# Layernorm factors of a fused transformer stack: one power each, with VectorE preparing mean and variance, under new per-engine orders

## The chip, the cores and the metric

The kernel runs on one core of one Trainium2 chip. The metric is the device time of one execution in microseconds (us), the median over repeated runs. A core has five engines that run side by side and meet only at semaphores: TensorE (PE in the profile; its weight loads are PEld), VectorE (DVE), ScalarE (ACT), GpSimd (POOL) and SyncE (SP), which here only issues transfers. Each engine takes its own instructions strictly in order, so an instruction that waits holds up all behind it on that engine.

## The reference

Input is x of 32 sequences, 256 tokens, 128 features, float32. Three blocks follow one another, each with a plain layernorm (no weights) in front and a residual around it:

```
x = x + 0.5 * ffn(ln(x))          # ffn(z) = (silu(z Wg) * (z Wu)) Wd, int8-like weights times 1/127, hidden 384
x = x + block(ln(x))              # block: a transformer block with its own norms, below
x = x + 0.5 * ffn(ln(x))          # same weights as the first

def ln(x):        return (x - mean) / sqrt(var + 1e-5)
def block(x):
    h = ln(x) * norm1_w + norm1_b           # a layernorm of what is already a layernorm
    q, k, v = h Wq, h Wk, h Wv              # 16 heads of 8, rotary embedding on q and k
    x = x + softmax(q k^T / sqrt(8) + mask) v Wo * ls1    # causal, window of 125 tokens
    h2 = ln(x) * norm2_w + norm2_b
    return x + (gelu(h2 W1 + b1) W2 + b2) * ls2           # 512 wide, exact gelu
```

So each token has four layernorm places, which the kernel calls `ffn1`, `attn`, `gelu` and `ffn2`. At `attn` two norms stand directly behind one another: one in front of the block, one inside it.

## The kernel before

The 8192 tokens are cut into 16 pieces of 512 tokens (two sequences each, "pairs" in the code, four tiles of 128 tokens). Every piece passes through the same 39 parts on TensorE and their companions on the other engines. The pieces are pipelined in software: five tables (`PE_ORDER`, `VE_ORDER`, `SC_ORDER`, `POOL_ORDER`, `SP_ORDER`) hold, for each engine, one round of parts as `(lag, name, ...)`. The function `walk` runs the rounds k = 0, 1, 2, ... and issues each part for piece k - lag if that piece exists. In the middle of the run every round does each part once, for different pieces; at both ends rounds are only partly filled. A table sets only the order on an engine; when something starts is settled by semaphores. A sixth table, `BANK`, says which PSUM bank a part of TensorE writes: X (four banks wide, for scores), O (for the products with V), and D0, D1, D2 for all else. Before a part may write its bank, TensorE waits until the last user's result has been read.

The parts that the argument needs, in the order in which one piece passes through them:

- `stat` (VectorE): `bn_stats` and `bn_aggr` give mean and variance of 512 tokens (4 columns of 128 partitions), into `mv`. `rs` (GpSimd): from these the factor `rstd` and the offset `shift` for each token. `lnx` (ScalarE): four activations that apply them. `lnT` (TensorE): four transposes. `lnh` (ScalarE): two copies out of PSUM. `lo` (GpSimd): what the first copy's rounding left over.
- `gate`, `up` (TensorE, three matmuls each, three chunks), `tanh` (ScalarE), `sg` and `mul` (VectorE), `down` (TensorE), `res` (VectorE): the feed-forward part, once as `ffn1` and once as `ffn2`.
- `qk` and `v` (TensorE), `rot` (VectorE) and `add` (GpSimd) for the rotary embedding, `vx` (ScalarE), then `blkq` and `blkk` (ScalarE). For each of the two sequences w: `max` in two units (TensorE) with `mx` (VectorE), `nm` (GpSimd), `nmT` (TensorE), `nmx` (ScalarE) for the row maxima, `main` in two units (TensorE, scores less maximum), `exp` (ScalarE, one for each unit), `pv` (TensorE), `norm` (VectorE). `pv` of a sequence waits for both of its `exp`.
- `uu` (GpSimd) writes the first norm's result, `wo` (TensorE), `u2` (VectorE), the norm `gelu`, `w1` (TensorE, four chunks), `gelu` (ScalarE, four), `w2` (TensorE), `x2` (VectorE), the norm `ffn2` and the second feed-forward part.

ScalarE holds one table of functions at a time. The program has a table load before the first of the four `gelu` of a round and one before the `exp` of sequence 1, unit 1 that follows them; each load stands behind the wait for the matmuls that feed it (`w1` chunk 0, and `main` of sequence 1, unit 1).

In the kernel before, GpSimd does all of `rs` (lines 331 to 361): minus the mean, variance plus epsilon, a power of -1/2 and a product; for `attn` the first norm's factor `by_u`, then what variance is left after it, plus epsilon, a second power, and two products, nine instructions that each wait for the one before.

Of the kernel before, what the change touches and what calls it, by code (L numbers as in the profile page):

```python
# [7 lines left out]
ACT = mybir.ActivationFunctionType  # L8
# [6 lines left out]
P = 128  # L15
# [37 lines left out]
def mask_widths(units, wide, edged):  # L53
# [12 lines left out]
    (3, "max", 1, 0), (4, "pv", 1), (1, "gate", "ffn1", 0), (1, "gate", "ffn1", 1), (3, "nmT", 0), (3, "max", 1, 1),  # L66
# [67 lines left out]
def build(nc, a):  # L134
    with ExitStack() as ctx:
# [21 lines left out]
        at = MASK_COLS  # L157
# [76 lines left out]
        rs_done = {b: count(f"rs_{b}", 8 if b == "attn" else 3) for b in LN}  # L234
# [591 lines left out]
```

## Time and profile before

| | us |
|---|---|
| median of 3 runs (range) | 837.11 (836.51 to 837.73) |
| the profiled execution's own time | 837.31 |
| its span, first to last instruction | 835.5 |

| engine | busy us | share of the span |
|---|---|---|
| PE | 746.0 | 89% |
| PEld | 635.9 | 76% |
| ACT | 541.8 | 65% |
| DVE | 502.3 | 60% |
| POOL | 458.5 | 55% |

The table is an average over a fill of about 150 us, some eleven full rounds, and an emptying of about 170 us. Starts in the timeline are read as follows: matmuls overlap in the pipeline, so the length of a part is the distance from its first start to the first start of the next part, not the time shown beside it. One line number serves several parts, so parts are told by their tiles: `D<-w,act` is `w2`, `D<-wdown,act` is `down`, `bx<-qT,kblk` is `main`, `bx<-kT,qblk` is `max`, `bo<-pT,...` is `pv`, `D<-ident,xn` is `lnT`, `D<-wqkv,full_attn` is `v`, `D<-hT_back,w` is `w1`, `nm<-bx` is `mx`.

### The profile page before, as it was taken

Reading aid. Unit: us, or ns where it says so; the run is one execution under the profiler, and the core shown is the slowest. Engines: PE = TensorE matmul, PEld = TensorE weight load, DVE = VectorE, ACT = ScalarE, POOL = GpSimd, SP = SyncE. Lnnn points to the kernel's source line nnn. Section 1 sums busy time; section 2 is a strip of 40 time slices with the busy share of each in tenths; the row PEclk is TensorE's granted clock in tenths of the full one; section 3 lists DMA queues with packets and bytes.
Section 4 is the critical chain, followed back from the end, with each engine's and each line's share of the span. In section 5 each row is a group of like instructions: output and inputs, shape, how many; then the busy total and the mean of one; then the engine's idle time right before and its main releaser. Section 6 shows DMA issues by size and latency. Waiting matters only on the chain.

```text
span 835.5 us, 29925 instructions
## 1 busy us (share of the span) xinstructions
PE 746.0 (89%) x12640; PEld 635.9 (76%) x12640; DVE 502.3 (60%) x1105; ACT 541.8 (65%) x944; POOL 458.5 (55%) x778
## 2 busy tenths in 40 slices
PE   1476889999999999999999999999999999898865
PEld 1355768888888878788888888788888888687753
DVE  4345665766577475767666575757666675654432
ACT  2145668677777676777677676776777775846432
POOL 4247565856656473856566464747566563735120
PEclk9777999999999999999999999999999999999997
DMA  4001000001010101010010101010010001010000
GB/s 138 13 1 27 11 19 16 14 14 29 8 34 4 40 2 40 3 28 16 11 32 7 37 2 40 3 40 3 13 29 9 22 5 26 3 28 3 14 13 13
DMA packets 55620, 16.86 MB, mean 20 GB/s; under 512 B 37696, under 2 KB 54976, under 8 KB 55488
## 3 DMA queue, kind: packets, MB, share of 16 engines
q1 hardware_dynamic: 55488, 14.95, 7.7%
q8 instruction: 101, 1.65, 0.9%
q14 instruction: 31, 0.25, 0.1%
HBM read 6.54 MB, written 4.19 MB: 13 GB/s over the span
## 4 chain that ended last, share of the span: by engine, by line
PE 73%; DVE 13%; ACT 7%; POOL 3%; issue 3%; DMA 0%; POOLq 0%; SPq 0%; DVEq 0%; ACTq 0%
PE bo L629 13%; PE D L559 10%; PE D L490 8%; PE bx L615 8%; PE D L650 7%; PE bx L587 6%; PE D L492 6%; PE D L491 5%; DVE nm L750 4%; DVE rden L756 3%; PE D L545 3%; DVE th L707 3%; PE bx L526 2%; ACT L479 2%; PE bx L610 2%
## 5 line engine op out<-in xcount | busy, mean ns | idle before, releaser
L750 DVE TENSOR_REDUCE nm<-bx 128x8 f32<-128x512 f32 (+4 forms) x160 | 145.4, 960 | 18.2 <-PE bx L587 12.0
L462 ACT ACTIVATE pT<-bx 128x1872 f32<-128x1872 f32 x64 | 111.6, 1743 | 55.6 <-PE bx L532 34.7
L629 PE MATMUL bo<-pT,vblk 128*32 128x156 f32 (+4 forms) x2048 | 98.6, 270 | 0.0
L559 PEld LDWEIGHTS D<-wdown,act 128*128 128x128 f32 x768 | 90.9, 195 | 9.2 <-DVE act L714 5.4
L559 PE MATMUL D<-wdown,act 128*128 128x128 f32 x768 | 94.3, 280 | 3.9 <-DVE act L714 3.9
L714 DVE TENSOR_TENSOR act<-th,D 128x512 f32<-128x512 f32 x96 | 65.4, 683 | 46.1 <-PE D L492 45.8
L629 PE MATMUL bo<-pT,fconst 128*32 128x156 f32 (+4 forms) x2048 | 93.0, 265 | 0.0
L707 DVE SCALAR_TENSOR_TENSOR th<-th,D 128x512 f32<-128x512 f32 x96 | 63.1, 680 | 48.7 <-ACT th L445 47.8
L445 ACT ACTIVATE th<-D 128x512 f32<-128x512 f32 x96 | 56.9, 595 | 44.7 <-PE D L492 42.8
L587 PE MATMUL bx<-kT,qblk 32*128 32x156 f32 (+3 forms) x2048 | 79.0, 292 | 3.6 <-DVE nm L750 3.6
L545 PE MATMUL D<-ident,xn 128*128 128x128 f32 x256 | 42.7, 293 | 36.1 <-ACT xn L418 34.7
L615 PE MATMUL bx<-qT,kblk 32*128 32x156 f32 (+4 forms) x2048 | 74.8, 283 | 0.0
L587 PEld LDWEIGHTS bx<-kT,qblk 32*128 32x128 f32 x2048 | 70.1, 190 | 5.6 <-DVE nm L750 4.0
L629 PEld LDWEIGHTS bo<-pT,vblk 128*32 128x32 f32 x2048 | 66.9, 138 | 5.6 <-issue 5.1
L384 POOL TENSOR_TENSOR rot<-rot,fconst 128x512 f32<-128x512 f32 x32 | 41.2, 1286 | 54.7 <-DVE rot L742 54.7
L364 POOL TENSOR_TENSOR hT_ffn<-full_ffn,hT_ffn 128x512 fp32r<-128x512 f32 x16 | 20.6, 1285 | 92.1 <-ACT hT_ffn L437 92.1
L615 PEld LDWEIGHTS bx<-qT,kblk 32*128 32x128 f32 x2048 | 66.6, 186 | 0.0
L545 PEld LDWEIGHTS D<-ident,xn 128*128 128x128 f32 x256 | 31.3, 149 | 43.8 <-issue 36.9
L756 DVE RECIPROCAL rden<-bo 128x256 f32<-128x256 f32 x32 | 56.1, 1753 | 13.1 <-PE bo L629 13.1
L650 PE MATMUL D<-w,act 128*128 128x128 f32 x512 | 61.4, 278 | 0.9 <-ACT act L479 0.9
L734 DVE TENSOR_TENSOR x<-x1b,D 128x512 f32<-128x512 f32 x16 | 11.0, 687 | 82.5 <-PE D L650 82.5
L650 PEld LDWEIGHTS D<-w,act 128*128 128x128 f32 x512 | 58.4, 192 | 1.9 <-ACT act L479 1.3
(134 smaller groups left out, 1765.0 us busy)
## 6 DMA issues: line engine op xcount, KB each, us to landing
x_in<-in_x SPq DMA_DIRECT2D x16, 256.0 KB, 3.4
vblk<-vn SPq DMA_DIRECT2D x256, 16.0 KB, 1.8
out_y<-x SPq DMA_DIRECT2D x16, 256.0 KB, 3.7
w<-in_w SPq DMA_DIRECT2D x2, 256.0 KB, 5.6
bconst<-in_bconst SPq DMA_DIRECT2D x1, 414.0 KB, 4.4
fconst<-in_fconst SPq DMA_DIRECT2D x1, 276.0 KB, 4.2
gate_i<-in_w_gate SPq DMA_DIRECT2D x1, 192.0 KB, 2.5
up_i<-in_w_up SPq DMA_DIRECT2D x1, 192.0 KB, 2.5
```

Of the source, the lines that this page charges most:

```text
L462: sc.activation(pT[w][:, :, at:at + wide], bxv[:, :, 0:wide], ACT.Exp, scale=HD ** -0.5).then_inc(exp_done.sem, 1)
L490: pe.matmul(to, still[0], moving[0], start=True, stop=False)
L545: mm = pe.transpose(to[:, t * P:(t + 1) * P], xn[SIDE[w]][:, t], ident[:])
L559: mm = pe.matmul(to[:, t * D:(t + 1) * D], act[SIDE[w]][:, n, t * P:(t + 1) * P], wdown[:, n], start=(n == 0), stop=(n == CH - 1))
L587: mm = pe.matmul(bxv[:, g, to:to + MAX_WIDE[b]], qblk[w][rows_of(g), b].rearrange("p j t -> p (j t)"), kT[par][rows_of(g), first:first + M ...
L615: mm = pe.matmul(bxv[:, g, to:to + n], kblk[w][rows_of(g), b].rearrange("p j t -> p (j t)"), qT[par][rows_of(g), w * T + b * BLK:w * T + b ...
L629: mm = pe.matmul(bo[rows_of(g), half * T + b * BLK:half * T + b * BLK + n], still, pT[w][:, g, at:at + n], start=(b == 0 and half == 0), s ...
L650: mm = pe.matmul(to[:, t * D:(t + 1) * D], act[BACK][:, n, t * P:(t + 1) * P], w2[:, n], start=(n == 0), stop=(n == CF - 1))
L707: ve.scalar_tensor_tensor(t, t, 1.0, bd[BANK["gate", w, c]][:], ALU.add, ALU.mult).then_inc(sg_done[w].sem, 1)
L714: ve.tensor_tensor(act[SIDE[w]][:, c], th[SIDE[w]][:, (CH * par + c) % 2], bd[BANK["up", w, c]][:], ALU.mult)\
L750: ins = ve.tensor_reduce(nm[w][:, run[0]:run[-1] + 1].rearrange("p b g -> p g b"), bxv[:, :, at:at + wide * len(run)].rearrange("p g (b c) ...
L756: ve.reciprocal(rden[:], bo[:, T:2 * T]).then_inc(rden_done.sem, 1)
```

## The change

The layernorm factors are computed in another way and split over two engines. VectorE, right behind `bn_aggr`, waits for its own result and writes minus the mean and variance plus epsilon into a new tile `lnv` (two instructions on 4 columns; three for `attn`). GpSimd then does one power and one product for each norm. For `attn` the two norms are taken together. With v the variance, the first factor is (v + eps)^-1/2, the variance left after it is v / (v + eps), and the second factor is (v / (v + eps) + eps)^-1/2; their product is (v + eps v + eps^2)^-1/2, which the code writes as (v + eps^2/(1+eps))^-1/2 times the constant (1+eps)^-1/2; the constant is folded into the weight `norm1` once at the start. The first norm's own factor `rstd_u`, which only `uu` needs, is a power at the start of `uu`. The constant tile `minus_one` goes. All five order tables, the lags in them and the bank table are new. The core of the diff:

```diff
+EPS_TWICE = EPS * EPS / (1 + EPS)
+TWICE = float(np.float32((1 + EPS) ** -0.5))
 PE_ORDER = (
-    (3, "max", 1, 0), (4, "pv", 1), (1, "gate", "ffn1", 0), (1, "gate", "ffn1", 1), (3, "nmT", 0), (3, "max", 1, 1),
+    (2, "max", 1, 1), (4, "w2"), (0, "lnT", "ffn1"), (1, "qk", 0), (3, "main", 1, 1), (1, "qk", 1), (1, "v"),
+    (0, "gate", "ffn1", 0), (3, "pv", 1), (0, "gate", "ffn1", 1), (4, "lnT", "ffn2"), (2, "main", 0, 0), (2, "nmT", 1),
...
 # GpSimd, part "rs"
-                    pool.wait_ge(mv_done[w].sem, mv_done[w].of(i))
+                    pool.wait_ge(lnv_done[w].sem, lnv_done[w].of(i))
                     pool.wait_ge(xn_done[w].sem, xn_done[w].of(i - 2))
-                    pool.wait_ge(rs.sem, rs.of(i - 1))
-                    pool.tensor_tensor(minus_mean[w][:], mean, minus_one[:], ALU.mult)
-                    pool.tensor_scalar(lnv[w][:, 0], var, EPS, None, ALU.add).then_inc(rs.sem, 1)
+                    pool.tensor_tensor(by[:], lnv[w][par][:, 0], mhalf[:], ALU.pow).then_inc(rs.sem, 1)
                     pool.wait_ge(rs.sem, rs.of(i, 1))
-                    if w != "attn":
-                        pool.tensor_tensor(by[:], lnv[w][:, 0], mhalf[:], ALU.pow).then_inc(rs.sem, 1)
...
-                    pool.tensor_tensor(off[:], minus_mean[w][:], lnr[par][:], ALU.mult).then_inc(rs.sem, 1)
+                    pool.tensor_tensor(off[:], lnv[w][par][:, 1], by[:], ALU.mult).then_inc(rs.sem, 1)
 # GpSimd, part "uu"
+                    pool.tensor_tensor(rstd_u[par][:], lnv["attn"][par][:, 2], mhalf[:], ALU.pow).then_inc(rs_u_done.sem, 1)
 # VectorE, part "stat", behind bn_aggr
+                    ve.wait_ge(mv_done[w].sem, mv_done[w].of(i))
+                    mean, var = mv[w][par][:, :, 0], mv[w][par][:, :, 1]
+                    ve.tensor_scalar(lnv[w][par][:, 1], mean, -1.0, None, ALU.mult)
+                    if w == "attn":
+                        ve.tensor_scalar(lnv[w][par][:, 2], var, EPS, None, ALU.add)
+                    ve.tensor_scalar(lnv[w][par][:, 0], var, EPS_TWICE if w == "attn" else EPS, None, ALU.add)\
+                        .then_inc(lnv_done[w].sem, 1)
```

Three places show what moved. The first is TensorE, from the end of `main` of sequence 1, unit 1 (its last matmuls, on 32 columns) to the first matmuls of `pv` of the same sequence. Before:

```order
L615 MATMUL bx<-qT,kblk 128x32 x4
L650 MATMUL D<-w,act 128x128 x16
L545 MATMUL D<-ident,xn 128x128 x4
L526 MATMUL bx<-bconst 128x508 x4
L587 MATMUL bx<-kT,qblk 128x64 x8
L587 MATMUL bx<-kT,qblk 128x96 x4
L587 MATMUL bx<-kT,qblk 128x128 x4
L587 MATMUL bx<-kT,qblk 128x156 x4
L629 MATMUL bo<-pT,vblk 32x156 x4
```

Now, in the same place (line numbers are those of the changed kernel, some 18 lower):

```order
L597 MATMUL bx<-qT,kblk 128x32 x4
L472 MATMUL D<-hT_attn,wqk 128x512
L473 MATMUL D<-hT_attn,wqk 128x512
L474 MATMUL D<-hT_attn,wqk 128x512
L556 MATMUL D<-wqkv,full_attn 128x128 x4
L472 MATMUL D<-hT_ffn,wgate 128x512
L473 MATMUL D<-hT_ffn,wgate 128x512
L474 MATMUL D<-hT_ffn,wgate 128x512
L611 MATMUL bo<-pT,vblk 32x156 x4
```

Between the scores and the product that needs their exponentials there stood `w2`, a `lnT` and a unit of `max`; now there stand one `qk`, `v` and one `gate`.

The second is VectorE, from `res` of the first feed-forward part (`x<-x_in,D`) to the row maxima of unit 0 of sequence 0 (`nm<-bx`). Before:

```order
L721 TENSOR_TENSOR x<-x_in,D 128x512
L690 BN_STATS stats_attn<-x 128x6 x4
L698 BN_AGGR mv_attn<-stats_attn 128x2 x4
L714 TENSOR_TENSOR act<-th,D 128x512
L690 BN_STATS stats_ffn<-x_in 128x6 x4
L698 BN_AGGR mv_ffn<-stats_ffn 128x2 x4
L750 TENSOR_REDUCE nm<-bx 128x4x2
L750 TENSOR_REDUCE nm<-bx 128x4 x3
```

Now:

```order
L711 TENSOR_TENSOR x<-x_in,D 128x512
L673 BN_STATS stats_attn<-x 128x6 x4
L681 BN_AGGR mv_attn<-stats_attn 128x2 x4
L685 TENSOR_SCALAR lnv_attn<-mv_attn 128x4
L687 TENSOR_SCALAR lnv_attn<-mv_attn 128x4
L688 TENSOR_SCALAR lnv_attn<-mv_attn 128x4
L740 TENSOR_REDUCE nm<-bx 128x4x2
L740 TENSOR_REDUCE nm<-bx 128x4 x3
```

A product and the statistics of the next piece left this stretch; the three small instructions came in. On TensorE, `max` of unit 0 and `pv` of sequence 0 now stand directly behind `down` of `ffn1`, and then `max` of unit 1, which waits for these row maxima.

The third is GpSimd, the factors of `attn`. Before:

```order
L339 TENSOR_TENSOR minus_mean_attn<-mv_attn,minus_one 128x4
L340 TENSOR_SCALAR lnv_attn<-mv_attn 128x4
L349 TENSOR_TENSOR rstd_u<-lnv_attn,mhalf 128x4
L351 TENSOR_TENSOR lnv_attn<-mv_attn,rstd_u 128x4
L353 TENSOR_TENSOR lnv_attn<-lnv_attn,rstd_u 128x4
L355 TENSOR_SCALAR lnv_attn<-lnv_attn 128x4
L357 TENSOR_TENSOR rstd_attn<-lnv_attn,mhalf 128x4
L359 TENSOR_TENSOR lnr<-rstd_attn,rstd_u 128x4
L361 TENSOR_TENSOR shift_attn<-minus_mean_attn,lnr 128x4
L364 TENSOR_TENSOR hT_back<-full_back,hT_back 128x512
```

Now, with the end of `uu` and the factors of `gelu` ahead of it:

```order
L351 TENSOR_TENSOR rstd_u<-lnv_attn,mhalf 128x4
L353 TENSOR_TENSOR x1b<-x,b2l 128x128 x4
L356 TENSOR_SCALAR u<-x,mv_attn,rstd_u 128x128 x4
L341 TENSOR_TENSOR shift_gelu<-lnv_gelu,rstd_gelu 128x4
L339 TENSOR_TENSOR rstd_attn<-lnv_attn,mhalf 128x4
L341 TENSOR_TENSOR shift_attn<-lnv_attn,rstd_attn 128x4
L339 TENSOR_TENSOR rstd_ffn<-lnv_ffn,mhalf 128x4
L341 TENSOR_TENSOR shift_ffn<-lnv_ffn,rstd_ffn 128x4
L344 TENSOR_TENSOR hT_back<-full_back,hT_back 128x512
```

Nine instructions became two, and the power for `rstd_u` went into `uu`.

## Rows read from the trace of the kernel before

**Rows 1.** A full round: start:end, length, busy us (instructions) by engine, granted clock.

```profile
434.34:480.83 46.49, 45.29 (x793) 39.07 (x792) 30.80 (x70) 33.77 (x60) 28.22 (x49) 1.00 0.09 20
```

**Rows 2.** Waits of TensorE and its weight loads in that round: us, times, longest.

```profile
PE D L490 <- ACT act L479: 0.7, 1, 0.7
PE bx L610 <- DVE nm L750: 0.4, 1, 0.4
PEld D L545 <- DVE th L707: 0.4, 1, 0.4
PEld D L597 <- issue: 0.6, 2, 0.3
...
PEld D L559 <- issue: 0.2, 1, 0.2
```

**Rows 3.** Timeline of TensorE in that round: start, length, what.

```profile
451.09 0.48 PE L490 MATMUL D<-hT_back,wup 128*128 128x512 f32 x1
...
451.87 1.05 PE L574 MATMUL D<-wqkv,full_attn 128*128 128x128 f32 x8
452.76 0.60 PE L545 MATMUL D<-ident,xn 128*128 128x128 f32 x4
453.29 0.39 PE L526 MATMUL bx<-bconst 32*128 32x508 bf16 x4
...
454.77 0.50 PE L629 MATMUL bo<-pT,vblk 128*32 128x156 f32 x8
...
458.21 1.08 PE L587 MATMUL bx<-kT,qblk 32*128 32x156 f32 x24
...
466.39 0.38 PE L526 MATMUL bx<-bconst 32*128 32x476 bf16 x4
...
468.08 3.84 PE L650 MATMUL D<-w,act 128*128 128x128 f32 x32
```

**Rows 4.** Timeline of ScalarE around the two table loads of that round.

```profile
463.02 1.28 ACT L479 ACT_TABLE_LOAD   x1 [3.66 <-PE D L492]
464.31 2.43 ACT L479 ACTIVATE act<-D,cols 128x512 f32<-128x512 f32 x4
...
468.30 1.28 ACT L462 ACT_TABLE_LOAD   x1
469.59 1.76 ACT L462 ACTIVATE pT<-bx 128x1904 f32<-128x1904 f32 x1
```

**Rows 5.** Timeline of VectorE and GpSimd around the norm `attn` of that round.

```profile
451.44 0.69 DVE L721 TENSOR_TENSOR x<-x_in,D 128x512 f32<-128x512 f32 x1 [1.25 <-PE D L559]
...
453.14 0.38 DVE L698 BATCH_NORM_AGGREGATE mv_attn<-stats_attn 128x2 f32<-128x6 f32 x4
...
455.27 2.44 DVE L750 TENSOR_REDUCE nm<-bx 128x8 f32<-128x512 f32 x4
...
455.77 0.23 POOL L355 TENSOR_SCALAR lnv_attn<-lnv_attn 128x4 f32<-128x4 f32 x1
456.08 1.04 POOL L357 TENSOR_TENSOR rstd_attn<-lnv_attn,mhalf 128x4 f32<-128x4 f32 x1
...
457.48 0.20 POOL L361 TENSOR_TENSOR shift_attn<-minus_mean_attn,lnr 128x4 f32<-128x4 f32 x1
```

**Rows 6.** Timeline of TensorE in the last rounds.

```profile
778.72 3.84 PE L650 MATMUL D<-w,act 128*128 128x128 f32 x32
...
788.47 1.09 PE L545 MATMUL D<-ident,xn 128*128 128x128 f32 x4 [2.48 <-ACT xn L418]
...
801.99 0.48 PE L490 MATMUL D<-hT_back,w 128*128 128x512 f32 x1
...
806.88 3.81 PE L650 MATMUL D<-w,act 128*128 128x128 f32 x32 [0.87 <-ACT act L479]
...
816.59 1.09 PE L545 MATMUL D<-ident,xn 128*128 128x128 f32 x4 [5.91 <-ACT xn L418]
820.29 0.77 PE L490 MATMUL D<-hT_back,wgate 128*128 128x512 f32 x1 [2.61 <-POOL hT_back L364]
```

More of the change, by code:

```diff
@@ L65 @@
 PE_ORDER = (
-    (3, "max", 1, 0), (4, "pv", 1), (1, "gate", "ffn1", 0), (1, "gate", "ffn1", 1), (3, "nmT", 0), (3, "max", 1, 1),
[5 rows of a table removed]
-    (1, "lnT", "attn"), (3, "main", 1, 1), (4, "w2"), (0, "lnT", "ffn1"),
+    (2, "max", 1, 1), (4, "w2"), (0, "lnT", "ffn1"), (1, "qk", 0), (3, "main", 1, 1), (1, "qk", 1), (1, "v"),
+    (0, "gate", "ffn1", 0), (3, "pv", 1), (0, "gate", "ffn1", 1), (4, "lnT", "ffn2"), (2, "main", 0, 0), (2, "nmT", 1),
[3 rows of a table added]
+    (1, "max", 0, 1), (3, "lnT", "gelu"), (0, "lnT", "attn"), (4, "down", "ffn2"), (1, "max", 1, 0), (3, "w1", 0),
@@ L73 @@
+    (3, "w1", 1), (3, "w1", 2), (3, "w1", 3), (1, "nmT", 0),
 )
 VE_ORDER = (
[3 rows of a table removed]
-    (2, "rot", 1), (5, "sg", "ffn2", 2), (1, "res", "ffn1"), (1, "stat", "attn"), (5, "mul", "ffn2", 2),
-    (0, "stat", "ffn1"), (2, "mx", 0, 0), (5, "res", "ffn2"), (2, "mx", 0, 1), (3, "norm", 0), (4, "x2"),
[5 rows of a table added]
 )
 SC_ORDER = (
-    (4, "gelu", 3), (0, "lnx", "ffn1"), (3, "exp", 1, 1), (0, "lnh", "ffn1"), (1, "lnh", "attn"), (4, "lnx", "ffn2"),
-    (0, "tanh", "ffn1", 0), (0, "tanh", "ffn1", 1), (2, "nmx", 0), (2, "blkk", 1), (4, "lnh", "ffn2"), (2, "exp", 0, 0),
@@ L84 @@
-    (0, "tanh", "ffn1", 2), (4, "tanh", "ffn2", 0), (2, "exp", 0, 1), (2, "nmx", 1), (4, "tanh", "ffn2", 1),
-    (3, "lnx", "gelu"), (2, "exp", 1, 0), (4, "tanh", "ffn2", 2), (1, "blkq", 0), (1, "blkq", 1), (1, "blkk", 0), (1, "vx"),
-    (3, "lnh", "gelu"), (0, "lnx", "attn"), (3, "gelu", 0), (3, "gelu", 1), (3, "gelu", 2),
+    (2, "vx"), (3, "blkk", 1), (1, "tanh", "ffn1", 0), (5, "lnh", "ffn2"), (1, "tanh", "ffn1", 1), (3, "nmx", 1),
+    (3, "exp", 0, 0), (5, "tanh", "ffn2", 0), (5, "tanh", "ffn2", 1), (2, "blkq", 0), (3, "exp", 0, 1),
@@ L87 @@
+    (1, "tanh", "ffn1", 2), (5, "tanh", "ffn2", 2), (3, "exp", 1, 0), (2, "blkk", 0), (2, "blkq", 1), (4, "lnx", "gelu"),
+    (1, "lnx", "attn"), (4, "lnh", "gelu"), (1, "lnh", "attn"), (4, "gelu", 0), (4, "gelu", 1), (4, "gelu", 2),
+    (4, "gelu", 3), (0, "lnx", "ffn1"), (2, "nmx", 0), (0, "lnh", "ffn1"), (3, "exp", 1, 1), (4, "lnx", "ffn2"),
 )
 POOL_ORDER = (
-    (5, "lo", "ffn2"), (3, "nm", 1), (4, "rs", "gelu"), (4, "ux"), (2, "add", 0), (2, "add", 1), (1, "rs", "attn"),
-    (4, "lo", "gelu"), (0, "rs", "ffn1"), (2, "nm", 0), (0, "lo", "ffn1"), (4, "rs", "ffn2"), (1, "lo", "attn"), (2, "uu"),
+    (1, "rs", "attn"), (0, "rs", "ffn1"), (4, "lo", "gelu"), (2, "nm", 0), (4, "ux"), (1, "lo", "attn"), (0, "lo", "ffn1"),
@@ L91 @@
+    (4, "rs", "ffn2"), (2, "nm", 1), (1, "add", 0), (4, "lo", "ffn2"), (1, "add", 1), (2, "uu"), (3, "rs", "gelu"),
 )
 SP_ORDER = (
-    (3, "vdma"), (0, "load"), (6, "store"),
+    (3, "vdma"), (0, "load"), (7, "store"),
 )
 BANK = {
[8 rows of a table removed]
[8 rows of a table added]
 }
@@ L167, in build @@
         cols = sb("cols", [P, 4 + CF])
+        norm1 = sb("norm1", [P, 1])
         rows = sb("rows", [P, 3, D])
@@ L184, in build @@
         mv = {b: two(f"mv_{b}", [P, NT, 2]) for b in LN}
-        lnv = {b: sb(f"lnv_{b}", [P, 4, NT]) for b in LN}
+        lnv = {b: two(f"lnv_{b}", [P, 3, NT]) for b in LN}
         rstd = {b: two(f"rstd_{b}", [P, NT]) for b in LN}
         rstd_u = two("rstd_u", [P, NT])
-        lnr = two("lnr", [P, NT])
-        minus_mean = {b: sb(f"minus_mean_{b}", [P, NT]) for b in LN}
         shift = {b: two(f"shift_{b}", [P, NT]) for b in LN}
@@ L233, in build @@
         mv_done = {b: count(f"mv_{b}") for b in LN}
-        rs_done = {b: count(f"rs_{b}", 8 if b == "attn" else 3) for b in LN}
+        lnv_done = {b: count(f"lnv_{b}") for b in LN}
+        rs_done = {b: count(f"rs_{b}", 2) for b in LN}
+        rs_u_done = count("rs_u_done")
         xn_done = {b: count(f"xn_{b}") for b in LN}
@@ L410, in part @@
                     src = {"ffn1": x_in, "attn": x1, "gelu": u, "ffn2": x2}[w][par]
-                    by = lnr[par] if w == "attn" else rstd[w][par]
+                    by = rstd[w][par]
                     if w == "ffn1":
@@ L426, in part @@
                         if i == 0:
[L427 removed]
+                            sc.wait_ge(scaled_done.sem, 5)
                     elif w == "ffn1":
@@ L438, in part @@
                         else:
-                            at = 0 if w == "attn" else 2
-                            ins = sc.activation(to[:], src[:], ACT.Identity, bias=cols[:, at + 1:at + 2], scale=cols[:, at:at + 1])
+                            weight, bias = (norm1[:], cols[:, 1:2]) if w == "attn" else (cols[:, 2:3], cols[:, 3:4])
+                            ins = sc.activation(to[:], src[:], ACT.Identity, bias=bias, scale=weight)
                     ins.then_inc(ht_done[w].sem, 1)
```

26 lines of the change are left out of this document (4 added, 22 removed), and 32 rows, old and new, of tables (BANK, PE_ORDER, VE_ORDER).

## The prediction

> **What bounds the kernel now.** I read the table of busy time first, then a full round cut out of the span, the waits of TensorE in it, and the timelines of the engines. TensorE is busy for 89% of the span, no other engine for more than 65%, so the middle of the run is TensorE's order. One full round lasts 46.48 us and TensorE is busy for 45.29 of it at a granted clock of 1.00, the 2.4 GHz level [rows 1]. The reader should see in the waits that little is left to win there: 0.71 us before the last chunk of `w1`, whose bank is that of the first and which waits for the first `gelu`; 0.37 (0.4 in the row) before a unit of `main`, for row maxima; and the weights of a `lnT` that stand for 0.4 behind VectorE, of which I count 0.3 as lost [rows 2]. That is 1.4 us, so TensorE's own time in a round is 46.5 - 1.4 = 45.1 us, and no order that leaves the parts as they are gets below that without shortening this own time. No factor of a norm is among these waits: in full rounds GpSimd's chain is hidden, though it is long. From the end of `bn_aggr` of `attn` (453.14 + 0.38 = 453.52) to the end of the offset (457.48 + 0.20 = 457.68) it takes 4.16 us [rows 5]. Only at the two ends, where TensorE has too few pieces to choose from, is it on the path.
>
> **The factors themselves.** Of the chain of 4.16 us there remain one power, 1.04, and one product, 0.20 [rows 5], with a hand-over of about 0.1 on each side of them, and three small instructions on VectorE. Those are not in this trace in that form. Nearest above is the same kind on GpSimd, 0.23; nearest below are the four `bn_aggr`, 0.38 together, 0.1 each [rows 5]. I take 0.1 each, as the engine is the same, plus 0.05 for VectorE's wait on itself: 0.35. The chain becomes 0.35 + 0.1 + 1.04 + 0.1 + 0.20 = 1.8, 2.4 us less for `attn`; the other norms lose about 0.2, as they had one power already. The Trainium skill, VectorE: DVE Perf Modes, in the section on the TRN2 errata, gives a fixed term of about 150 cycles for an instruction out of SBUF, an estimate of 0.16 us for each of the three; no row here shows it, and by it the wait worked out below would be about 0.5.
>
> In full rounds these 2.4 us buy nothing by themselves. GpSimd's work goes down (28.22 of 46.5 us busy), VectorE's goes up by nine small instructions, 0.9 us on 30.80 [rows 1]; both have room, and so has GpSimd for the power that now opens `uu`. The folded constant costs one small instruction at the start.
>
> **What the new order does to a full round.** I laid the new table out with the lengths of the parts in the old round and looked for parts whose input comes late. Most have over half a microsecond of room. Three places don't.
>
> First, `pv` of sequence 1. It needs the exponentials of `main` unit 1 of that sequence, and that `exp` is the one with a table load in front of it, which the program lets start only once `main` is done. `main` ends at 468.08, the load starts at 468.30, the exponential runs from 469.59 to 471.35 [rows 3, 4]: 3.3 us from the end of `main` until `pv` may start. Before, `w2` alone (3.84 in the row) covered that. Now there stand one `qk`, `v` and one `gate`. A part of three matmuls takes 0.78 (451.09 to 451.87), `v` 0.89 (451.87 to 452.76) [rows 3]: 0.78 + 0.89 + 0.78 = 2.45. TensorE waits 3.3 - 2.45 = 0.85 us in each round that has a table load. Queued behind `pv` are all parts of the round, so nothing fills the hole. Bounds: 0.6 to 1.1, as a change of tile shape can add or take 0.1 at either end.
>
> The load row is followed by its activation 0.01 us after it ends [rows 4]. The Trainium skill, ScalarE: Activation LUTs, section What ACT_TABLE_LOAD costs, adds a drain of 1.38 us to the load's 1.28; by that rule this wait would be 2.2, and the trace does not agree, as no such gap stands in its rows.
>
> Second, `max` unit 1 of sequence 0. Its bank X is free when VectorE has reduced unit 0, and VectorE now first does `res` of `ffn1` and the statistics of `attn`. From the end of `down` (451.09) `res` starts 0.35 later and `bn_aggr` ends at 453.52, 2.43 after `down` [rows 3, 5]. Add 0.35 for the small instructions and 2.44 for the reduction [rows 5]: 5.2 us. TensorE has only `max` unit 0 and `pv` to do meanwhile, 453.29 to 458.21, 4.9 us [rows 3]. Wait 0.3; bounds 0 (small instructions hidden) and 0.75 (0.23 each, as on GpSimd).
>
> Third, the chain behind that same `exp` (the norm `ffn2`, `vx`, `blkk`, `tanh`, `lnh` on ScalarE, in that order) reaches the bank of a `nmT` and the first `gate` of `ffn2` about when TensorE does, once `pv` is late. I give it 0.1, between 0 and 0.4.
>
> The wait of 0.71 at `w1` stays, since the banks still repeat after three chunks. The waits for `main` and at `lnT` of `ffn2` go, as their inputs are now over a microsecond early. So the round is 45.1 + 0.71 + 0.85 + 0.3 + 0.1 = 47.1 us, 0.6 more than before; with the bounds, 0.2 to 1.1 more. There are 11 such rounds between the first piece's `w2` and the last piece's first `gate`: + 6.6 us, + 2 to + 12.
>
> **The two ends.** At the start the factors are on the path: the first piece's `ffn1` and `attn` norms save 0.2 to 0.8 and 2.4. Later in the filling, `max` of sequence 1 stands directly behind `max` of sequence 0 with no back stage of an earlier piece between them, so part of the gain is waited for there. I take - 2.5, between - 5 and 0.
>
> At the end, the last pieces stand alone and the order of their parts is the path. From `w2` of the last piece but one to `w2` of the last there passed 806.88 - 778.72 = 28.2 us, with `lnT` of `ffn2` 9.75 after the first `w2`, and `w1` 13.5 after that [rows 6]. Now `w2` (3.84) is followed by `main` (466.39 to 468.08, 1.7), the 3.3 until `exp` is done, and `pv` (454.77 to 458.21, 3.4) [rows 3, 4] before that `lnT`: 12.3, which is 2.5 more. Then two `gate` stand ahead of `wo`, which in the old order came directly behind `lnT`. They need the norm's copies; from a `lnT` to its first `gate` the last round took 820.29 - 816.59 = 3.7 at a lower clock [rows 6], so I put about 3 for it and 1.5 for the two parts, less 0.9 that `lnT` takes anyway: + 3.6. The shorter norm and a `wo` at full clock give some back, as do two emptier rounds ahead of it, 1.7 together by my layout. Sum + 4.4, between 0 and + 7.
>
> **Sum.** Against the profiled execution's own 837.31 us, which lies 0.2 above the median of the three runs: - 2.5 + 6.6 + 4.4 = + 8.5, so 845.8 by that execution and 845.6 for the median. The bounds taken together give 838 to 852 for this case.
>
> **Rivals.** *TensorE's own time falls (not slower).* The 45.1 us hold short stops where a weight load waits for nothing but its issue, six rows from 0.6 down to 0.2, 2.4 us in all [rows 2]. If the new order has its operands ready earlier and half of them vanish, the round is 47.1 - 1.2 = 45.9, - 0.6 against before: - 6.6 for 11 rounds, with - 2.5 and + 3 at the ends, 831 us. It decides from 0.8 us per round on. For it: many inputs are now early. Against: the waits for weights stand at changes of tile shape, and the new table has as many of those.
>
> *The waits only change places (same).* If the `exp` wait takes in the other two, and VectorE's small instructions are nearly free, the round is 46.7, and the ends cancel: 838.
>
> *The closed form doesn't shorten what it is meant to.* The trace of full rounds speaks for this, and I have it in the sum; it would matter if the changed kernel at its start were not earlier at the first `lnT` of `attn`. Without the - 2.5 the time is 848.
>
> *Everything late adds up (much slower).* The small instructions cost 0.23 each, or the load has the drain of 1.38 us that the page named above gives: 0.45 to 1.4 us per round more, 851 to 861. The rows speak against the drain.
>
> **How the numbers follow.** Forecast, slower by the waits at `pv` and `max`: 0.70 (0.04 of it with a closed form that shortens nothing). Own time falls: 0.14. Places only change: 0.10. Much slower: 0.06. Differences under 0.2% (1.7 us) can't be told from none. Slower gets 0.67 of the first and the 0.06; the same gets 0.02 of the first and 0.09 of the third; faster gets the 0.14 and the last hundredths of the first and third: 0.73, 0.11, 0.16. The range that leaves out no more than 2 in 10 reaches from 833, inside the case of a faster own time, to 853; the likeliest case's own range is 838 to 852.
>
> **What would show it.** In the changed profile a full round of 46.9 to 47.4; a wait of `bo` matmuls for ScalarE of 0.6 to 1.1 in about 15 rounds, with the table load and its `exp` just before; a wait of `bx<-kT,qblk` for `nm` of about 0.3; small VectorE instructions of 0.1 or so; GpSimd's factors of `attn` in two instructions, 1.3 us. The prediction is wrong if the round is at or under 46.5 us, if `pv` starts without waiting for `exp`, or if the emptying, from the last `gate` of `ffn1` on, is not longer than before.

## The result, and the profile after

The changed kernel takes 852.16 us in the median of four runs (849.18 to 852.54), the kernel before 837.23 on the same chip (836.51 to 837.73): a ratio of 1.0171, interval 1.0147 to 1.0195. It is slower by 14.9 us; 8.5 were forecast. In the profiled executions the span goes from 835.5 to 850.2.

The page's busy time by engine, and TensorE's granted clock in 40 slices, in tenths (the granted clock is a share of full speed: 1.00 is the 2.4 GHz level, 0.50 the 1.2 GHz one):

```profile
PE 750.5 (88%) x12640; PEld 640.1 (75%) x12640; DVE 528.1 (62%) x1250; ACT 543.4 (64%) x944; POOL 416.7 (49%) x585
...
PEclk9787799999999999999999999999999999989998
```

GpSimd is less busy than before and VectorE more, as the diff says. TensorE issues as many matmuls (12640 in both) and is busy 4.5 us longer. The loss must be in waits or in the clock. In the kernel before, the clock's digits stand below 9 in the first slices (9777) and in the last (7) alone; that they now fall in more slices of the end is the first hint.

I cut both spans at the first matmul of `w2` of pieces 0, 12, 13, 14 and 15 (start:end, length, busy us and instructions of PE, PEld, DVE, ACT and POOL, granted clock, DMA). First before, then after:

```profile
0.00:142.71 142.71, 95.97 (x1458) 77.30 (x1458) 74.46 (x175) 70.26 (x132) 76.11 (x132) 0.89 0.12 32
142.71:700.50 557.79, 543.32 (x9485) 468.71 (x9481) 368.76 (x808) 403.73 (x705) 337.00 (x572) 1.00 0.09 19
700.50:742.56 42.06, 37.84 (x745) 32.04 (x741) 24.27 (x45) 27.88 (x46) 21.84 (x34) 1.00 0.07 14
742.56:778.72 36.16, 32.75 (x659) 27.98 (x655) 17.25 (x34) 21.05 (x31) 13.64 (x24) 1.00 0.07 18
778.72:806.88 28.16, 21.16 (x235) 18.09 (x231) 10.79 (x27) 14.38 (x22) 7.04 (x11) 0.94 0.04 10
806.88:835.50 28.62, 14.98 (x78) 11.77 (x78) 6.75 (x16) 4.53 (x9) 2.89 (x5) 0.82 0.03 10
```

```profile
0.00:143.06 143.06, 97.68 (x1475) 78.83 (x1475) 79.29 (x202) 70.75 (x132) 66.94 (x94) 0.88 0.13 35
143.06:705.85 562.79, 543.97 (x9485) 469.94 (x9481) 388.56 (x914) 406.00 (x708) 306.57 (x430) 1.00 0.08 18
705.85:747.51 41.66, 37.68 (x744) 32.31 (x740) 24.83 (x49) 26.68 (x44) 20.77 (x30) 1.00 0.10 22
747.51:786.88 39.37, 32.67 (x578) 27.98 (x575) 17.41 (x36) 21.14 (x30) 13.80 (x21) 0.91 0.03 9
786.88:821.22 34.34, 24.23 (x295) 20.11 (x295) 11.08 (x31) 14.27 (x22) 6.19 (x7) 0.95 0.03 9
821.22:850.20 28.98, 14.31 (x78) 10.95 (x78) 6.90 (x18) 4.53 (x9) 2.48 (x3) 0.88 0.03 10
```

| stretch | before | after | difference | forecast |
|---|---|---|---|---|
| filling, to the first `w2` | 142.71 | 143.06 | + 0.4 | - 2.5 |
| twelve rounds | 557.79 | 562.79 | + 5.0 | + 6.6 (for 11) |
| last three `w2` to `w2` | 106.38 | 115.37 | + 9.0 | + 4.4, with the next row |
| the last `w2` to the end | 28.62 | 28.98 | + 0.4 | |

The marks do not cut the work in quite the same place: the new table issues 17 matmul instructions more ahead of the first `w2` (1475 against 1458), with 1.7 us more of busy time. Cut at the last piece's first `gate`, as the forecast did, the emptying is 172.4 us before (from 663.14) and 183.0 after (from 667.20).

**A full round.** One round of after, and all waits of TensorE proper in it:

```profile
424.64:471.51 46.87, 45.30 (x794) 39.14 (x790) 32.49 (x77) 33.86 (x60) 25.64 (x36) 1.00 0.09 20
```

```profile
PE bo L611 <- ACT pT L444: 0.8, 1, 0.8
PE D L472 <- ACT act L461: 0.7, 1, 0.7
```

Against [rows 1] the round is 0.38 longer with TensorE as busy (45.30 and 45.29). The wait of `main` in [rows 2] is gone, that of `w1` (the row `PE D L472`) has stayed, and the wait of `pv` (`PE bo L611`) is new. The timelines of TensorE and ScalarE about it, which answer to [rows 3, 4]:

```profile
476.42 0.38 PE L508 MATMUL bx<-bconst 32*128 32x476 bf16 x4
...
476.86 1.33 PE L597 MATMUL bx<-qT,kblk 32*128 32x156 f32 x40
478.11 0.50 PE L472 MATMUL D<-hT_attn,wqk 128*128 128x512 f32 x1
...
481.50 0.50 PE L611 MATMUL bo<-pT,vblk 128*32 128x156 f32 x8 [0.80 <-ACT pT L444]
```

```profile
478.31 1.28 ACT L444 ACT_TABLE_LOAD   x1 [1.31 <-PE bx L597]
479.60 1.76 ACT L444 ACTIVATE pT<-bx 128x1904 f32<-128x1904 f32 x1
```

`main` ends at 478.11, the load starts 0.2 later, the exponential ends at 481.36, `pv` starts at 481.50. The reader sees the chain that the forecast described, 0.80 where it had 0.85.

**The norm.** VectorE and GpSimd around `attn`, against [rows 5]:

```profile
456.81 0.38 DVE L681 BATCH_NORM_AGGREGATE mv_attn<-stats_attn 128x2 f32<-128x6 f32 x4
457.23 0.17 DVE L685 TENSOR_SCALAR lnv_attn<-mv_attn 128x4 f32<-128x4 f32 x1
457.30 0.16 DVE L687 TENSOR_SCALAR lnv_attn<-mv_attn 128x4 f32<-128x4 f32 x1
457.38 0.17 DVE L688 TENSOR_SCALAR lnv_attn<-mv_attn 128x4 f32<-128x4 f32 x1
```

```profile
457.62 1.01 POOL L339 TENSOR_TENSOR rstd_attn<-lnv_attn,mhalf 128x4 f32<-128x4 f32 x1 [5.96 <-DVE lnv_attn L688]
458.70 0.20 POOL L341 TENSOR_TENSOR shift_attn<-lnv_attn,rstd_attn 128x4 f32<-128x4 f32 x1
```

From the end of `bn_aggr` (457.19) to the end of the offset (458.90) there are 1.71 us, where there were 4.16.

**The emptying.** TensorE between the last two `w2`, against [rows 6]:

```profile
786.88 3.81 PE L632 MATMUL D<-w,act 128*128 128x128 f32 x32 [0.87 <-ACT act L461]
...
795.70 0.50 PE L611 MATMUL bo<-pT,vblk 128*32 128x156 f32 x8 [3.32 <-ACT pT L444]
...
796.77 0.83 PE L611 MATMUL bo<-pT,fconst 128*32 128x156 f32 x8
797.29 0.83 PE L611 MATMUL bo<-pT,vblk 128*32 128x156 f32 x8
...
800.81 0.66 PE L527 MATMUL D<-ident,xn 128*128 128x128 f32 x4
804.07 0.47 PE L472 MATMUL D<-hT_back,wgate 128*128 128x512 f32 x1 [2.60 <-POOL hT_back L344]
...
821.22 3.81 PE L632 MATMUL D<-w,act 128*128 128x128 f32 x32 [0.87 <-ACT act L461]
```

`lnT` of `ffn2` comes 13.93 us after `w2`, where it was 9.75. `pv` waits for 3.32 and then needs 5.1 us instead of 3.44: its groups start 0.52 apart, which is the 1.2 GHz level; at 2.4 GHz it is 0.26 (rows of clock_held below). One piece earlier the same wait (756.36) is followed by a `pv` of 6.2 us:

```profile
756.30:762.50 6.20, 6.14 (x128) 5.61 (x128) 0.00 (x0) 3.05 (x8) 1.20 (x3) 0.53 0.02 4
```

### The profile page after: what moved, and what is told of

Its sections match the earlier page's. It is cut to its first block, busy times and chain, and to the rows that moved or that the text cites. A ratio compares the mean times of both kernels' runs of the same rounds, so it can differ in the third digit from the quotient of the medians.

```text
span 850.2 us, 29876 instructions
## 1 busy us (share of the span) xinstructions
PE 750.5 (88%) x12640; PEld 640.1 (75%) x12640; DVE 528.1 (62%) x1250; ACT 543.4 (64%) x944; POOL 416.7 (49%) x585
## 4 chain that ended last, share of the span: by engine, by line
PE 66%; DVE 11%; ACT 11%; issue 7%; POOL 5%; DMA 0%; POOLq 0%; DVEq 0%; SPq 0%; ACTq 0%
PE D L541 10%; PE bo L611 8%; PE D L472 8%; PE bx L569 7%; PE bx L597 7%; PE D L632 6%; PE D L474 5%; PE D L473 5%; DVE nm L740 4%; ACT pT L444 3%; PE D L527 3%; ACT L461 2%; PE bx L508 2%; ACT L444 2%; ACT act L461 2%
## 5 line engine op out<-in xcount | busy, mean ns | idle before, releaser
L697 DVE SCALAR_TENSOR_TENSOR th<-th,D 128x512 f32<-128x512 f32 x96 | 65.7, 686 | 104.8 <-ACT th L427 104.6
L611 PE MATMUL bo<-pT,vblk 128*32 128x156 f32 (+4 forms) x2048 | 103.6, 276 | 17.8 <-ACT pT L444 17.8
L344 POOL TENSOR_TENSOR hT_back<-full_back,hT_back 128x512 fp32r<-128x512 f32 x32 | 40.9, 1279 | 120.5 <-ACT hT_back L422 63.4
L611 PE MATMUL bo<-pT,fconst 128*32 128x156 f32 (+4 forms) x2048 | 98.2, 271 | 0.0
L541 PE MATMUL D<-wdown,act 128*128 128x128 f32 x768 | 91.4, 275 | 5.6 <-DVE act L704 5.5
L541 PEld LDWEIGHTS D<-wdown,act 128*128 128x128 f32 x768 | 89.1, 192 | 8.6 <-DVE th L697 5.9
L611 PEld LDWEIGHTS bo<-pT,vblk 128*32 128x32 f32 x2048 | 71.5, 139 | 26.7 <-issue 26.2
L704 DVE TENSOR_TENSOR act<-th,D 128x512 f32<-128x512 f32 x96 | 65.0, 685 | 16.4 <-PE D L474 15.6
L339 POOL TENSOR_TENSOR rstd_attn<-lnv_attn,mhalf 128x4 f32<-128x4 f32 x16 | 16.1, 1009 | 105.4 <-DVE lnv_attn L688 105.4
L527 PE MATMUL D<-ident,xn 128*128 128x128 f32 x256 | 40.6, 293 | 28.0 <-ACT xn L400 28.0
L611 PEld LDWEIGHTS bo<-pT,fconst 128*32 128x32 f32 x2048 | 64.8, 114 | 0.5
```

The costliest lines, as they stand in the source:

```text
L344: pool.tensor_tensor(hT[w][1][:], full[w][:], hT[w][0][:].bitcast(F32), ALU.subtract).then_inc(lo_done[w].sem, 1)
L527: mm = pe.transpose(to[:, t * P:(t + 1) * P], xn[SIDE[w]][:, t], ident[:])
L541: mm = pe.matmul(to[:, t * D:(t + 1) * D], act[SIDE[w]][:, n, t * P:(t + 1) * P], wdown[:, n], start=(n == 0), stop=(n == CH - 1))
L611: mm = pe.matmul(bo[rows_of(g), half * T + b * BLK:half * T + b * BLK + n], still, pT[w][:, g, at:at + n], start=(b == 0 and half == 0), s ...
L697: ve.scalar_tensor_tensor(t, t, 1.0, bd[BANK["gate", w, c]][:], ALU.add, ALU.mult).then_inc(sg_done[w].sem, 1)
L704: ve.tensor_tensor(act[SIDE[w]][:, c], th[SIDE[w]][:, (CH * par + c) % 2], bd[BANK["up", w, c]][:], ALU.mult)\
```

## The experiments

My first theory: the loss is made by the orders and not by the factors; in full rounds by the wait at `pv`, in the emptying by the same wait without cover, by the two `gate` ahead of `wo`, and by TensorE's clock, which falls where it stands. Rivals were that the factors cost VectorE too much, that waits only move, and that the clock falls for reasons of its own. Each ratio is to the kernel before on the same chip; stretches are cut at the same starts of `w2` as in the table above.

**factors_old_orders.** The five tables of the kernel before with the new factors' code.

> The new factors (one power each, three or two small VectorE instructions, the power in front of uu) under the order and bank tables of the kernel before. Theory: the loss is made by the new orders, and the factors buy only the filling, where GpSimd's chain is on the path: 836 us, between 834 and 837.5, and a full round of 46.5. Rival: VectorE's small instructions (0.16 each in the changed kernel's trace, nine a round, 1.5 us) delay the reductions of the maxima that TensorE waits for, 0.3 a round or more: 840 us or above.

Measured: 838.76 us (834.5 to 841.94), ratio 1.0031 (1.0012 to 1.0051). The first `w2` stands at 137.94, 4.8 earlier than before; twelve rounds take 560.65, 2.9 more; the thirteenth takes 45.06 instead of 42.06. In it TensorE waits 1.59 for the rounded copies ahead of a `gate`, and the matmuls behind this stop run at the lower clock:

```profile
710.00:722.00 12.00, 9.62 (x134) 7.10 (x135) 6.53 (x17) 5.27 (x6) 11.30 (x16) 0.72 0.01 1
```

The total misses my expectation, and both theories hold a part. A round is 46.71: the first reduction of the maxima starts 4.46 us after the residual instead of 3.83, because in this order five small instructions lie between, and max unit 1 is 0.22 later. So the factors pay back in each round some of what the filling gained. How much of the 4.8 is theirs is not shown by this run, as the granted clock of the filling is also higher, 0.91 against 0.89. But they don't make the 14.9.

**main_ahead.** One swap on TensorE.

```
-    (1, "qk", 0), (3, "main", 1, 1), (1, "qk", 1),
+    (3, "main", 1, 1), (1, "qk", 0), (1, "qk", 1),
```

> The changed kernel with one swap on TensorE: main unit 1 of sequence 1 ahead of qk 0 instead of behind it, so that qk 0, qk 1, v and one gate (0.78 + 0.78 + 0.89 + 0.78 = 3.23) stand between it and pv, against 3.3 for the table load and the exponential. Theory: the wait of 0.80 before pv falls to about 0.1 in full rounds, nothing takes its place, and the round is 46.2; over 12 to 13 rounds 8 to 9 us less, 843.5 us; the waits of 3.3 in the last rounds stay. Rival: the parts behind pv are late too and the wait only moves to them (lnT or the first gate of ffn2): 850 to 852 us.

Measured: 845.07 us, ratio 1.0108 (1.0091 to 1.0125); twelve rounds of 46.19. Of TensorE's waits between 400 and 500 us one kind is left:

```profile
PE D L472 <- ACT act L461: 1.4, 2, 0.7
```

The wait at `pv` is gone and has moved nowhere. With it the new order's round is already shorter than the old one's 46.48. The filling and the last stretch were 1.1 and 1.5 longer than in after's profile.

**both_swaps.** Also `(3, "w1", 0)` ahead of `(1, "max", 1, 0)`.

> The kernel of the run before with main ahead of qk 0, and with a second swap: max unit 0 of sequence 1 stands between the first and the second chunk of w1 instead of ahead of the first, so that the first gelu, with its table load, is done before the fourth chunk asks for its bank. Theory: the wait of 0.72 at w1 in each full round goes too, as 1.9 us of max then lie between the chunks: a round of 45.5 (46.17 less 0.72), 12 rounds, 8 to 9 us less than with the first swap alone, 836 us. Rival: the reduction of that max unit comes later by one chunk, max unit 1 waits for it and TensorE wins nothing: 844 to 846 us.

Measured: 842.36 us, ratio 1.0077 (1.0063 to 1.009). The round is as expected, 45.60, and the rest is not: the first `w2` comes at 148.16, 5.1 later than in after, the granted clock of that stretch 0.85. Swaps that won 15.6 us in twelve rounds gave 5 back in the filling at a lower clock; the same orders with the clock held in the filling (best_fill, below) have the first `w2` at 141.56. That is still 2.7 behind after_all_held (138.89) at the same granted 0.95, so the clock is not shown to be all of it.

**no_gelu_table.** `ACT.Gelu` becomes `ACT.Tanh`, so this kernel leaves out the gelu and computes another function.

> The changed kernel with tanh in place of gelu, so that another function is computed there and ScalarE loads no table between gelu and exp (two loads of 1.28 us a round go). Theory: both waits of a full round, 0.80 at pv and 0.72 at w1, hang on these loads and go: a round of 45.4, 18 us in 12 rounds, and in the last rounds pv stands 2.0 instead of 3.3: 829 us, between 826 and 834. Rival: the waits are set by the order of ScalarE's queue and not by the loads: 845 us or more.

Measured: 817.71 us, ratio 0.979 (0.9774 to 0.9805); a round of 45.03, and no wait of TensorE is listed in its full rounds. Both waits hang on the two table loads: the trace has no load in these rounds, and the activation itself lasts as long (0.69 us each in both kernels). The round lost 0.3 more than the two waits; from where stays open.

**old_factors_new_orders.** The new tables with the nine instructions of GpSimd.

> The new order and bank tables with the factors of the kernel before (nine instructions of GpSimd for attn, 4.16 us). Theory: the new orders leave the norm of attn some 0.9 us of room before lnT of attn, so that a chain 2.4 us longer is late by 1.5 in each round, and by more in the filling: 18 us in 12 rounds and 5 in the filling, 870 to 880 us. Rival: the closed form is not needed, as the factors stay hidden in full rounds in this order too, and only the filling loses: 855 to 858 us.

Measured: 878.07 us, ratio 1.0505 (1.0491 to 1.052); a round of 48.50, the first `w2` at 148.51. Its waits over three rounds:

```profile
PE D L545 <- ACT xn L418: 4.6, 3, 1.5
```

In the new order the closed form is no luxury: without it `lnT` of `attn` is late by 1.5 in each round. The new orders are slower than the old ones, and still need the short chain.

**clock_held.** Spare matmuls ahead of the last two `pv`.

```
+ if w == 1 and i >= 14:
+     for n in range(13):
+         pe.matmul(bo[:], w12[0][:, 0:P], w12[1][:], start=True, stop=True, ...)
  pe.wait_ge(exp_done.sem, exp_done.of(i, 2 * w + 2))
```

> The changed kernel with 13 spare matmuls of 512 columns (0.235 us each, 3.1 us together) into bank O in front of pv of sequence 1 of the last two pieces, where TensorE stands for 3.3 us; their result is overwritten. Theory: TensorE fell to its lower clock because it stood, and those two pv (6.2 and 5.1 us instead of 3.44) run at the higher clock again: 2.8 + 1.7 = 4.4 us less, 847.7 us. Rival: the clock falls in these rounds for another reason, or the time that pv loses is hidden behind the norm that follows: 851 to 853 us.

Measured: 849.85 us, ratio 1.0169 (1.0155 to 1.0183): no difference to after that can be told. The trace shows why:

```profile
755.71 0.50 PE L614 MATMUL bo<-pT,vblk 128*32 128x156 f32 x8
756.03 0.45 PE L614 MATMUL bo<-pT,fconst 128*32 128x156 f32 x8
756.29 0.45 PE L614 MATMUL bo<-pT,vblk 128*32 128x156 f32 x8
...
759.14 0.66 PE L527 MATMUL D<-ident,xn 128*128 128x128 f32 x4
```

```profile
792.20:795.60 3.40, 3.40 (x128) 3.34 (x128) 0.00 (x0) 1.46 (x4) 0.00 (x0) 1.00 0.02 5
795.60:798.80 3.20, 0.68 (x16) 0.42 (x4) 2.18 (x2) 1.08 (x2) 1.27 (x1) 1.00 0.00 0
798.80:803.00 4.20, 4.10 (x14) 3.35 (x14) 1.37 (x2) 1.19 (x2) 0.00 (x0) 0.59 0.00 0
```

Both `pv` run at the higher clock again in 3.4 us, and from `w2` of piece 13 to that of piece 14 the 39.37 become 36.51, as the theory said. But in the next stretch the clock falls behind the next stop (2.61 for the rounded copies), so 34.34 becomes 33.84 only, and the end from the last `w2` on is 1.6 longer at a granted 0.76. The theory is right about the cause at these two `pv`, and its 4.4 us did not reach the total: the fall that was prevented at one stop came at the next.

**ends_as_old.** From round k = 18 on `main` goes ahead of `w2` and `wo` behind `lnT`; on VectorE `u2` goes ahead of the `sg`.

```
+ if order is PE_ORDER and k >= 18:
+     order = ahead((3, "main", 1, 1), (4, "w2"))
+     order = ahead((3, "wo"), (2, "main", 0, 0))
+ if order is VE_ORDER and k >= 19:
+     order = ahead((4, "u2"), (5, "sg", "ffn2", 0))
```

> The changed kernel with the order of the kernel before in the last two rounds alone: main ahead of w2, wo directly behind lnT of ffn2, and on VectorE u2 ahead of the two sg. Theory: the emptying is long because the new table, right or wrong for full rounds, puts w2 ahead of main and two gates ahead of wo: from w2 of the last piece but one to w2 of the last 34.3 becomes 28 to 29, 5 to 6 us less, 846.5 us. Rival: that stretch is set by the chains of ScalarE and GpSimd behind the norm whatever TensorE's order is: 1 us less at most, 851 us.

Measured: 850.61 us, ratio 1.0172 (1.0155 to 1.0189). Between the last two `w2` there are 30.39 us instead of 34.34. But `main` now stands ahead of the `w2` that marks the cut, so its matmuls count in the stretch ahead, which grows from 39.37 to 40.09; both together take 70.48 instead of 73.71, 3.2 of the expected 5 to 6. Three places were moved at once, so their shares are not known. The total shows little of it, as the end is 1.5 longer (30.46) at a granted 0.76 against 0.88.

**after_all_held and before_all_held.** Now spare matmuls stand at the large stops of the emptying and of the first pieces in the filling, in both kernels, with their orders untouched (the spare matmuls write banks that the next part overwrites). **before_held** has them in the emptying alone.

> The kernel before with spare matmuls in its last waits (9 and 23 ahead of lnT of ffn2 of the last two pieces, 10 ahead of the last first gate) and nothing else. Theory: the gates of the last two pieces run at the higher clock, where the profile of before shows 0.55 and 0.82 granted; 2 to 3 us less, 833 us: so much of the best kernel's gain is of the spare matmuls and has nothing to do with the change. Rival: ScalarE, VectorE and GpSimd set the end, no gain, 835.6.

> The changed kernel, its order untouched, with spare matmuls in the stops of the filling (those of the run before) and of the emptying (13 ahead of pv of sequence 1 of the last two pieces, 10 ahead of the first gate of ffn2 of the last two, 23 ahead of the last lnT of ffn2), so that TensorE keeps its higher clock. Theory: of the 14.9 us lost, the lower clock made the part that the forecast had not counted: 4 to 5 us in the emptying go, 3 in the filling, 843 us; full rounds stay at 46.87. Rival: the emptying is longer by its order alone, and the clock's part is made up by waits behind it: 848 us or more.

> The kernel before with spare matmuls in the stops of the filling (25 ahead of lnT of attn of the first piece, 6 ahead of lnT of ffn1 of the second, 10 ahead of the first gate of the first two, 12 ahead of max unit 1 of sequence 0 of the first piece) and of the emptying (as in the run before with them). Theory: 834.3 less some 3 for the filling, 831 us; w2 of the first piece at 139 to 140 us, and with both kernels at the higher clock the changed one's filling is ahead by the 2.5 us forecast for its shorter factors. Rival: the filling of before waits for GpSimd's factors and VectorE and not for TensorE's clock: 834 us.

Measured: before_held 834.32 us, ratio 0.9977 (0.9967 to 0.9986), 1.5 us of the 2 to 3 expected; before_all_held 829.18, 0.9912 (0.9898 to 0.9926); after_all_held 842.67, 1.0074 (1.0059 to 1.0088). Filling and end of before_all_held, then of after_all_held, in the columns of the first table:

```profile
0.00:136.51 136.51, 100.57 (x1521) 82.80 (x1521) 74.29 (x175) 70.27 (x132) 76.16 (x132) 0.97 0.13 34
...
800.12:826.90 26.78, 19.74 (x111) 16.11 (x111) 6.69 (x16) 4.54 (x9) 2.92 (x5) 1.00 0.04 10
```

```profile
0.00:138.89 138.89, 104.42 (x1541) 87.13 (x1541) 77.97 (x202) 70.91 (x132) 66.68 (x94) 0.95 0.14 36
...
812.49:840.30 27.81, 20.22 (x111) 15.95 (x111) 6.90 (x18) 4.53 (x9) 2.50 (x3) 0.99 0.04 10
```

With the clock held at these stops the kernels differ by 13.4 us of span: filling + 2.4, twelve rounds + 5.1 (557.77 and 562.89), the last three `w2` + 4.9 (105.84 and 110.71), end + 1.0. What the spare matmuls give back is nearly the same in all (8.6 us before, 9.9 after, by the spans), but in other places: before gains 6.2 of it in the filling, 0.5 between the last three `w2` and 1.8 at the end, after 4.2, 4.7 and 1.2. From the first `w2` on both run at 0.99 to 1.00, so there the 11 us between them are the change's and not the clock's.

In the filling the clock is not out of the way. At `down` of the third piece after_all_held is ahead, 81.2 against 83.5 us, with 0.96 granted to both up to there; that is near the 2.5 that I expected of the factors. At `down` of the fourth it is behind, 120.9 against 119.9. Between the two, the same 697 matmuls take 39.68 us at a granted 0.91 in after_all_held and 36.42 at 1.00 in before_all_held, and TensorE is busy for 33.77 against 31.11. So 2.7 of the 3.3 lost there is matmuls at the lower clock, behind waits that the new order has and that these runs left unfilled. My expectation that the whole filling would be ahead by 2.5 falls.

**best and best_fill.** Both swaps, the old order in the last rounds, and spare matmuls in the emptying; best_fill has them in the filling too.

> Both swaps, the old order in the last two rounds, and spare matmuls of 0.235 us where TensorE stands in the last rounds (13 ahead of pv of the last piece but one, 8 and 23 ahead of lnT of ffn2 of the last two pieces, 10 ahead of the last first gate). Theory: these act at different places and add up: 836 from both swaps, less 4 for the order (measured between the last two w2) and less 3 to 5 for pv and gates at the higher clock: 828 us, faster than both kernels. Rival: the clock falls at the next stop instead, as in the run with spare matmuls at pv alone, and the emptying gives back most: 833 us or more.

> The best kernel so far (both swaps, old order in the last two rounds, spare matmuls in the last waits) with spare matmuls in the first waits too: ahead of the first gate of the first piece (10), of lnT of attn of the first and lnT of ffn1 of the second piece (20, 12), of max unit 1 of both sequences of the first piece (14, 10) and of the first w1 (9). Theory: the filling loses to TensorE's lower clock, 0.66 granted between 60 and 80 us; held at the higher one w2 of the first piece comes 3 to 5 us sooner, 827.5 us in all. Rival: in the filling the chains of the other engines set the time, TensorE's clock is off the path, and nothing is gained, or the spare matmuls stand in the way: 831 us or more.

Measured: best 831.41 us, ratio 0.9952 (0.9939 to 0.9964), between its theory and its rival; best_fill 826.61, ratio 0.9888 (0.9872 to 0.9905). best_fill beats both kernels: 1.1% faster than before, with the first `w2` at 141.56 instead of best's 146.14, rounds of 45.59 and a granted clock of 1.00 in each stretch from that `w2` on. Most of the gain is not the change's: the old kernel with held clock has 0.9912 (0.9898 to 0.9926), an interval that overlaps with best_fill's, so that the repaired orders are ahead of it is not shown.

## Why the prediction was off in size

Slower, by the wait that it named, was right. The sum was 8.5 and the profiled spans differ by 14.7. The 852.16 lies just above the 838 to 852 of the likeliest case and 0.8 below the upper end of the range, 853. Cut as the forecast cut it, at the last piece's first `gate`, filling and rounds make + 4.1, as forecast. That is luck: the filling came out 2.9 above its term and the rounds 2.9 below theirs. The emptying makes + 10.6 where + 4.4 stood. Filling and emptying both lie above their own bounds (0 and + 7). Those bounds, simply added, would have given 834 to 856; 838 to 852 counts on errors that offset one another.

*The factors.* The chain of 1.8 us is 1.71. The three small instructions take 0.36 in all, as forecast: each lasts 0.16 to 0.17 in its row, but they start 0.07 to 0.08 apart. The Trainium skill, VectorE: DVE Perf Modes, section on the TRN2 errata, gives the fixed term of about 150 cycles from which the prediction had an estimate of 0.16 us each. The trace agrees with it in the length of a row, and not in the sum of 0.5 for the three.

*The round.* 46.87 instead of 47.1. `pv` waits 0.80 (0.85 forecast), `w1` 0.72 as before. The step that missed is the second place: max unit 1 of sequence 0 loses about 0.1 (pv's last group starts at 459.67, max at 459.96, before 458.04 and 458.21) and not 0.3; the third place shows no wait. TensorE's own time is 46.87 - 0.80 - 0.72 - 0.1 = 45.25 against 45.1: the rival of a falling own time did not come. The exponential starts 0.01 after the load's end, so no drain stands in this trace either. The Trainium skill, ScalarE: Activation LUTs, section What ACT_TABLE_LOAD costs, adds a drain of 1.38 us to each load; the trace does not agree.

*The filling.* - 2.5 was forecast and + 0.4 came. The step that failed is taking the factors' saving as the term and the new order's waits only as a discount on it. The saving itself is there: at `down` of the third piece the changed kernel and factors_old_orders stand at the same 84.5, the kernel before at 89.6 (granted 0.86, 0.86 and 0.83 up to there; at 0.96 in both held kernels 2.2 us lie between them). The loss follows up to `down` of the fourth piece, in before, factors_old_orders and after:

```profile
89.62:126.04 36.42, 31.15 (x697) 26.39 (x696) 24.53 (x52) 23.29 (x43) 23.48 (x42) 1.00 0.08 17
84.53:121.28 36.75, 31.08 (x697) 26.41 (x696) 25.29 (x59) 23.20 (x43) 21.58 (x32) 1.00 0.08 17
84.50:125.06 40.56, 34.70 (x697) 28.89 (x697) 25.82 (x61) 21.86 (x39) 21.57 (x33) 0.87 0.08 16
```

With the same factors and the old orders this stretch takes 36.75; with the new ones 40.56, and 3.6 of the 3.8 between them is longer busy time for the same 697 matmuls. In the new order the maxima of the two sequences stand behind one another, and TensorE waits for their reductions:

```profile
95.74 0.39 PE L508 MATMUL bx<-bconst 32*128 32x508 bf16 x4 [1.62 <-DVE nm L740]
...
100.55 1.94 PE L569 MATMUL bx<-kT,qblk 32*128 32x156 f32 x24 [2.09 <-DVE nm L740]
```

Behind the second wait the granted clock is 0.72 (100 to 112 us). So the new order's cost in the filling is mainly the lower clock behind its waits; no run filled just these two waits to show it alone. The last part, to the first `w2`, is 1.3 longer (18.00 and 16.67) at 1.00 in both; a part of this is that the marks cut the work elsewhere.

*The emptying.* + 4.4 was forecast; between the last three `w2` and at the end + 9.4 came. The steps in it were sized well at the higher clock: in after_all_held `lnT` of `ffn2` comes 12.2 us after the last but one `w2` (12.3 forecast), and the last three `w2` make + 4.9. The end's + 1.0 was not forecast: it lies between the first `gate` and `down` of the last piece (8.2 against 7.2 us), where the new table has two `gate` ahead of the first `up` and that `up` waits 1.47 for VectorE. Not in the sum at all was what a stop of 3.3 us does to the matmuls behind it: `pv` of 6.2 and 5.1 us where I put 3.4, some 4.4 us together. The forecast speaks of a lower clock at one `gate` of the old kernel, and doesn't ask which new stops would bring more of it.

## What to carry to other kernels

A shorter chain is worth what waits for it, and here an order had been rewritten around it that pays more for a new wait than the chain gave. Where TensorE sets the time, look at what stands on it between a part whose result another engine must process, with a table load on the way, and the part that waits for this; one part moved there was worth 0.7 us a round. At both ends of a pipeline price a new stop of TensorE twice, once for the stop and once for work behind it that may run at half the clock. Hold the clock with spare matmuls before orders are compared, and read the granted clock of each stretch to see whether it was held.

## What the hardware showed unasked

The clock falls behind stops of TensorE at the ends, not in full rounds: after a stop of 3.3 us `pv` was granted 0.53, and 1.00 where spare matmuls had filled that stop; held at pv, it fell behind the next stop of 2.6 (0.59). Not each stop brings a fall: in the profile of after the same stop of 2.60 (804.07), behind a `pv` that had run at the lower clock, is followed by matmuls 0.23 us apart, which is the higher level. The Trainium skill, TensorE: Matmul & The Clock Gate, section HAM oscillation, tells of bursts of matmuls with long waits for DMA between them, behind each of which the array starts at half its rate. The stops here are waits for ScalarE and GpSimd; by the 0.53 the trace agrees.

What the clock costs varies from run to run: the end from the last `w2` on took 28.98 us in after at a granted 0.88, and 30.61 at 0.76 in clock_held, with the same instructions there, and the twelve runs of factors_old_orders go from 834.5 us (0.980 granted over the run) to 841.94 (0.970). Differences of 1 to 3 us between such kernels are therefore read from the stretches and not from the totals.
